# GpSimd's products and sums over 1024 columns issued as four instructions over 256 columns each

## What was changed

Each product, each sum of the scan and each x1a of GpSimd becomes a loop of four instructions over 256 columns, with the semaphore on the last. All waits stay where they were, ahead of the first. The lists in `ORDER` are new for all engines; the items are the same ones. Of them the diff below shows two places: the end of TensorE's list, and the start of GpSimd's.

```diff
@@ -42,202 +42,201 @@
 ORDER = {
     "PE": """
...
-        Ld7/6 Lg9/6 Lu9/6 Ld8/6 Lg10/6 Lu10/6 Ld9/6 Fg0/7 Fu0/7 Ld10/6 Fg1/7 Fu1/7 Fd0/7 Fg2/7 Fd1/7 Fu2/7 Fg3/7 Fu3/7 Fd2/7
...
-        Fd9/7 Fu10/7 Fd10/7 c0/7 c1/7 xa0/7 xa1/7 d0/7 d1/7 Lg0/7 Lu0/7 Lg1/7 Lu1/7 Lg2/7 Ld0/7 Lu2/7 Ld1/7 Lg3/7 Lu3/7
...
+        y0/7 y1/7 c0/6 c1/6 xa0/6 xa1/6 a0/7 a1/7 score/7 d0/6 d1/6 at0/7 Lg0/6 at1/7 Lu0/6 Lg1/6 Lu1/6 Lg2/6 Lu2/6 Ld0/6
+        Ld1/6 Ld2/6 h0/7 h1/7 Fg0/7 Fu0/7 Fg1/7 Fu1/7 Fg2/7 Fd0/7 Fu2/7 Fd1/7 Fg3/7 Fd2/7 Fu3/7 Fg4/7 Fu4/7 Fd3/7 Fg5/7
+        Fd4/7 Fu5/7 Fg6/7 Fu6/7 Fd5/7 Fg7/7 Fd6/7 Fu7/7 Fg8/7 Fu8/7 Fd7/7 Fg9/7 Fd8/7 Fu9/7 Fg10/7 Fu10/7 Fd9/7 Lg3/6 Lu3/6
+        Fd10/7 Lg4/6 Lu4/6 Ld3/6 Lg5/6 Lu5/6 Lg6/6 Lu6/6 Ld4/6 Lg7/6 c0/7 Lu7/6 c1/7 Lg8/6 xa0/7 Lu8/6 xa1/7 Lg9/6 Ld5/6
...
     "POOL": """
-        dbu0/0 dbu1/0 dbu2/0 add0/0 dbu3/0 add1/0 dbu4/0 add2/0 dbu5/0 add3/0 dbu6/0 add4/0 dbu7/0 add5/0 dbu8/0 add6/0
-        add7/0 dbu9/0 add8/0 dbu10/0 add9/0 dbu11/0 dbu12/0 add10/0 dbu13/0 add11/0 dbu14/0 add12/0 dbu15/0 add13/0 dbu0/1
...
+        dbu0/0 dbu1/0 dbu2/0 add0/0 dbu3/0 add1/0 dbu4/0 add2/0 add3/0 dbu5/0 dbu6/0 add4/0 add5/0 dbu7/0 add6/0 dbu8/0
+        add7/0 dbu9/0 dbu10/0 add8/0 dbu11/0 add9/0 dbu12/0 add10/0 dbu13/0 add11/0 dbu14/0 add12/0 dbu15/0 add13/0 dbu0/1
...
@@ -1269,16 +1268,18 @@
                         round_read(pool, "bc", n, s)
                         if k >= 3:
                             pool.wait_ge(acc_done, k - 2)
-                        b_row = bcs[k % 3][:, 0:1, :].broadcast_to([P, KD, T])
-                        nc.gpsimd.tensor_tensor(dBu[k % 3][:, :, :], du[:, :, :], b_row, ALU.mult).then_inc(dbu_ready, 1)
+                        for e in range(KD):
+                            last = nc.gpsimd.tensor_tensor(dBu[k % 3][:, e, :], du[:, e, :], bcs[k % 3][:, 0, :], ALU.mult)
+                        last.then_inc(dbu_ready, 1)
                     elif kind == "add":
                         pool.wait_ge(hc_ready, 2 * k + 2)
                         if n == 0:
                             pool.wait_ge(acc0_ready, s + 1)
                         if k:
                             pool.wait_ge(acc_done, k)
-                        nc.gpsimd.tensor_tensor(acc[:, :, :], acc[:, :, :], dBu[k % 3][:, :, :], ALU.add)\
-                            .then_inc(acc_done, 1)
+                        for e in range(KD):
+                            last = nc.gpsimd.tensor_tensor(acc[:, e, :], acc[:, e, :], dBu[k % 3][:, e, :], ALU.add)
+                        last.then_inc(acc_done, 1)
                     elif kind in ("Fl", "Ll"):
                         c = chunk[kind[0], n, s]
                         m = HCH[n] if kind[0] == "L" else P
@@ -1288,7 +1289,11 @@
                     elif kind == "x1a":
                         pool.wait_ge(a_ready, s + 1)
                         xx = x1[s % 2]
-                        nc.gpsimd.tensor_tensor(xx[:, :, :], xx[:, :, :], a[:, :, :], ALU.add).then_inc(x1a_done, 1)
+                        for e in range(2 * NT):
+                            part = slice(e % 2 * T, (e % 2 + 1) * T)
+                            last = nc.gpsimd.tensor_tensor(xx[:, e // 2, part], xx[:, e // 2, part], a[:, e // 2, part],
+                                                           ALU.add)
+                        last.then_inc(x1a_done, 1)
```

More of the change, by code:

```diff
@@ L49 @@
[L49 to L68, removed]
@@ new lines @@
+        xp0/0 xp1/0 bdt/0 dl0/0 dl1/0 bc0/0 bc1/0 bc2/0 xp0/1 xp1/1 bc3/0 bdt/1 bc4/0 dl0/1 ws0/0 wvo0/0 dl1/1 ws1/0 wvo1/0
+        bc5/0 wvo2/0 bc6/0 wvo3/0 q/1 wvo4/0 k/1 bc7/0 bc8/0 bc9/0 bc10/0 tmean/0 bc11/0 bc12/0 bc13/0 bc14/0 bc15/0 bc0/1
+        bc1/1 e0/1 e1/1 t0/1 e2/1 t1/1 e3/1 bc2/1 t2/1 t3/1 xp0/2 y0/0 xp1/2 y1/0 bdt/2 bc3/1 dl0/2 dl1/2 a0/0 a1/0 bc4/1
+        at0/0 score/0 at1/0 bc5/1 bc6/1 bc7/1 bc8/1 h0/0 h1/0 bc9/1 Fg0/0 Fu0/0 Fg1/0 bc10/1 Fu1/0 Fg2/0 Fu2/0 bc11/1 Fg3/0
+        Fd0/0 Fu3/0 Fd1/0 Fg4/0 bc12/1 Fu4/0 Fd2/0 Fg5/0 Fd3/0 Fu5/0 bc13/1 Fg6/0 Fd4/0 Fu6/0 Fd5/0 Fg7/0 bc14/1 Fu7/0
@@ new lines @@
+        bc15/1 Fg8/0 Fd6/0 Fu8/0 bc0/2 Fg9/0 Fd7/0 Fu9/0 Fg10/0 bc1/2 Fu10/0 Fd8/0 Fd9/0 bc2/2 Fd10/0 bc3/2 y0/1 y1/1 c0/0
+        xp0/3 c1/0 xp1/3 xa0/0 bc4/2 xa1/0 bc5/2 a0/1 a1/1 score/1 d0/0 d1/0 at0/1 Lg0/0 at1/1 bdt/3 Lu0/0 bc6/2 Lg1/0 Lu1/0
+        dl0/3 Lg2/0 dl1/3 Lu2/0 bc7/2 bc8/2 Ld0/0 Lg3/0 Lu3/0 Ld1/0 Lg4/0 Lu4/0 q/3 Lg5/0 k/3 Lu5/0 Ld2/0 Lg6/0 Ld3/0 Lu6/0
+        Ld4/0 Lg7/0 h0/1 Lu7/0 Ld5/0 Lg8/0 Ld6/0 Lu8/0 h1/1 Lg9/0 Ld7/0 Lu9/0 bc9/2 Lg10/0 Ld8/0 Lu10/0 bc10/2 Fg0/1 Ld9/0
+        Fu0/1 bc11/2 Fg1/1 Ld10/0 Fu1/1 bc12/2 Fg2/1 Fd0/1 Fu2/1 Fg3/1 bc13/2 Fu3/1 Fd1/1 Fg4/1 Fd2/1 Fu4/1 bc14/2 Fg5/1
@@ new lines @@
+        Fd3/1 Fu5/1 Fd4/1 Fg6/1 bc15/2 Fu6/1 Fg7/1 bc0/3 Fu7/1 Fd5/1 Fg8/1 Fd6/1 Fu8/1 e0/3 Fg9/1 e1/3 Fu9/1 Fd7/1 Fg10/1
+        Fd8/1 Fu10/1 bc1/3 Fd9/1 bc2/3 Fd10/1 bc3/3 y0/2 y1/2 xp0/4 xp1/4 c0/1 c1/1 bc4/3 xa0/1 bc5/3 xa1/1 bc6/3 t0/3 a0/2
+        e2/3 t1/3 e3/3 a1/2 t2/3 d0/1 t3/3 d1/1 score/2 Lg0/1 at0/2 Lu0/1 bdt/4 Lg1/1 dl0/4 Lu1/1 dl1/4 Lg2/1 Ld0/1 Lu2/1
+        Ld1/1 Lg3/1 at1/2 Lu3/1 bc7/3 Lg4/1 Lu4/1 Ld2/1 Lg5/1 bc8/3 Lu5/1 bc9/3 Lg6/1 Lu6/1 Ld3/1 Lg7/1 Lu7/1 Ld4/1 Lg8/1
+        Lu8/1 Ld5/1 Ld6/1 Lg9/1 h0/2 Lu9/1 Ld7/1 Lg10/1 Ld8/1 Lu10/1 h1/2 bc10/3 Ld9/1 Fg0/2 Ld10/1 Fu0/2 bc11/3 Fg1/2 Fu1/2
@@ new lines @@
+        Fg2/2 Fd0/2 Fu2/2 bc12/3 Fg3/2 Fu3/2 Fd1/2 Fg4/2 Fd2/2 Fu4/2 bc13/3 Fg5/2 Fd3/2 Fu5/2 Fd4/2 Fg6/2 bc14/3 Fu6/2
+        bc15/3 Fg7/2 Fd5/2 Fu7/2 bc0/4 Fg8/2 Fd6/2 Fu8/2 Fg9/2 bc1/4 Fu9/2 Fg10/2 Fd7/2 Fu10/2 Fd8/2 bc2/4 Fd9/2 bc3/4
+        Fd10/2 bc4/4 y0/3 y1/3 xp0/5 xp1/5 c0/2 c1/2 xa0/2 xa1/2 a0/3 a1/3 bc5/4 score/3 d0/2 bdt/5 dl0/5 d1/2 dl1/5 Lg0/2
+        at0/3 Lu0/2 at1/3 Lg1/2 bc6/4 Lu1/2 Ld0/2 Lg2/2 Lu2/2 q/5 Lg3/2 k/5 Lu3/2 Ld1/2 Lg4/2 bc7/4 Lu4/2 Ld2/2 Lg5/2 bc8/4
+        Lu5/2 Ld3/2 Lg6/2 Lu6/2 Ld4/2 Lg7/2 h0/3 Lu7/2 Ld5/2 Lg8/2 Ld6/2 Lu8/2 h1/3 Lg9/2 Ld7/2 Lu9/2 bc9/4 Lg10/2 Ld8/2
@@ new lines @@
+        Lu10/2 bc10/4 Fg0/3 Ld9/2 Fu0/3 Fg1/3 Ld10/2 Fu1/3 bc11/4 Fg2/3 Fd0/3 Fu2/3 bc12/4 Fg3/3 Fu3/3 Fd1/3 Fg4/3 bc13/4
+        Fu4/3 Fd2/3 Fg5/3 Fd3/3 Fu5/3 Fd4/3 Fg6/3 bc14/4 Fu6/3 Fd5/3 Fg7/3 bc15/4 Fu7/3 Fg8/3 Fd6/3 Fu8/3 bc0/5 Fg9/3 bc1/5
+        Fu9/3 e0/5 Fg10/3 e1/5 Fd7/3 Fu10/3 Fd8/3 Fd9/3 bc2/5 Fd10/3 bc3/5 y0/4 y1/4 xp0/6 c0/3 xp1/6 c1/3 bc4/5 xa0/3 bc5/5
+        xa1/3 bc6/5 t0/5 a0/4 e2/5 t1/5 e3/5 a1/4 t2/5 d0/3 t3/5 d1/3 score/4 Lg0/3 at0/4 bdt/6 Lu0/3 dl0/6 Lg1/3 dl1/6
+        Lu1/3 Ld0/3 Lg2/3 at1/4 Lu2/3 bc7/5 Lg3/3 Lu3/3 Lg4/3 Ld1/3 Lu4/3 Ld2/3 Lg5/3 Ld3/3 Lu5/3 Ld4/3 Lg6/3 bc8/5 Lu6/3
@@ new lines @@
+        bc9/5 Lg7/3 Lu7/3 h0/4 h1/4 Lg8/3 Ld5/3 Lu8/3 Lg9/3 Ld6/3 Lu9/3 bc10/5 Lg10/3 Ld7/3 Lu10/3 Ld8/3 Fg0/4 Ld9/3 Fu0/4
+        bc11/5 Fg1/4 Ld10/3 Fu1/4 bc12/5 Fg2/4 Fu2/4 Fd0/4 Fg3/4 Fd1/4 Fu3/4 Fd2/4 Fg4/4 bc13/5 Fu4/4 bc14/5 Fg5/4 Fd3/4
+        Fu5/4 bc15/5 Fg6/4 Fu6/4 Fd4/4 Fg7/4 bc0/6 Fu7/4 Fd5/4 Fg8/4 Fd6/4 Fu8/4 bc1/6 Fg9/4 Fd7/4 Fu9/4 bc2/6 Fg10/4 Fd8/4
+        Fu10/4 bc3/6 Fd9/4 Fd10/4 y0/5 xp0/7 xp1/7 y1/5 bc4/6 c0/4 c1/4 xa0/4 xa1/4 a0/5 a1/5 bc5/6 d0/4 d1/4 bdt/7 Lg0/4
+        dl0/7 Lu0/4 dl1/7 Lg1/4 at0/5 Lu1/4 at1/5 Lg2/4 Ld0/4 Lu2/4 score/5 Lg3/4 Ld1/4 q/7 Lu3/4 k/7 Lg4/4 Ld2/4 Lu4/4
@@ new lines @@
+        bc6/6 Lg5/4 Ld3/4 Lu5/4 h0/5 Lg6/4 h1/5 Lu6/4 bc7/6 Lg7/4 Ld4/4 Lu7/4 Ld5/4 Lg8/4 Ld6/4 Lu8/4 bc8/6 Lg9/4 bc9/6
+        Lu9/4 Ld7/4 Lg10/4 Lu10/4 bc10/6 Fg0/5 Ld8/4 Fu0/5 Ld9/4 Fg1/5 bc11/6 Fu1/5 Ld10/4 Fg2/5 Fu2/5 bc12/6 Fg3/5 Fd0/5
+        Fu3/5 Fd1/5 Fg4/5 Fd2/5 Fu4/5 Fd3/5 Fg5/5 bc13/6 Fu5/5 bc14/6 Fg6/5 Fd4/5 Fu6/5 bc15/6 Fg7/5 Fd5/5 Fu7/5 Fg8/5 bc0/7
+        Fu8/5 Fd6/5 Fg9/5 Fd7/5 Fu9/5 e0/7 Fg10/5 e1/7 Fu10/5 Fd8/5 bc1/7 Fd9/5 Fd10/5 bc2/7 y0/6 y1/6 c0/5 c1/5 bc3/7 xa0/5
+        xa1/5 bc4/7 t0/7 a0/6 e2/7 t1/7 e3/7 a1/6 t2/7 d0/5 t3/7 d1/5 score/6 Lg0/5 at0/6 Lu0/5 at1/6 Lg1/5 Ld0/5 Lu1/5
@@ new lines @@
+        Ld8/7 Lg10/7 Lu10/7 Ld9/7 Ld10/7""",
+    "ACT": """
+        xp0/0 conv0/0 xp1/0 conv1/0 u/0 acc0/0 bdt/0 zroot/0 bdt2/0 dl0/0 dl1/0 bc0/0 sp/0 bc1/0 bc2/0 z/0 exp0.0/0 exp0.1/0
+        xp0/1 conv0/1 xp1/1 exp1.0/0 conv1/1 u/1 exp1.1/0 bc3/0 exp2.0/0 bdt/1 exp2.1/0 bc4/0 bdt2/1 exp3.0/0 dl0/1 exp3.1/0
+        exp4.0/0 wvo0/0 dl1/1 abs0/0 sp/1 abs1/0 cvt0/0 abs2/0 cvt1/0 abs3/0 cvt2/0 wvo1/0 bc5/0 abs4/0 cvt3/0 wvo2/0 abs5/0
+        cvt4/0 bc6/0 cvt5/0 abs6/0 q/1 abs7/0 cvt6/0 wvo3/0 cvt7/0 abs8/0 k/1 wvo4/0 abs9/0 cvt8/0 exp4.1/0 abs10/0 cvt9/0
+        exp5.0/0 abs11/0 cvt10/0 exp5.1/0 abs12/0 cvt11/0 abs13/0 cvt12/0 exp6.0/0 bc7/0 exp6.1/0 abs14/0 bc8/0 abs15/0
+        exp7.0/0 cvt13/0 abs16/0 exp7.1/0 abs17/0 cvt14/0 bc9/0 cvt15/0 exp8.0/0 abs18/0 cvt16/0 exp8.1/0 cvt17/0 bc10/0
+        exp9.0/0 cvt18/0 exp9.1/0 bc11/0 exp10.0/0 exp10.1/0 bc12/0 exp11.0/0 exp11.1/0 bc13/0 exp12.0/0 exp12.1/0 bc14/0
+        exp13.0/0 exp13.1/0 bc15/0 exp14.0/0 exp14.1/0 bc0/1 exp15.0/0 exp15.1/0 bc1/1 exp0.0/1 e0/1 e1/1 t0/1 exp0.1/1 e2/1
```

(54 more changed lines are left out.)

245 lines of the change are left out of this document (83 added, 162 removed).

## What the kernel has to compute

```python
# layer 1: selective scan; state is (channels, 16), one step per token
def step(state, xs):
    d_t, B_t, C_t, u_t = xs
    dA = jnp.exp(d_t[..., None] * A)
    state = state * dA + (d_t * u_t)[..., None] * B_t[:, None, :]
    y_t = jnp.einsum('ben,bn->be', state, C_t)
    return (state, y_t)
...
y = (y + D[None, :, None] * u) * jax.nn.silu(z)
...
    x = x + _L0_xattn_ref(ctx_1024, _layernorm(x, axis=-1), ...)  # the scan, gated by z
    x = x + _L0_ffn_ref(_layernorm(x, axis=-1), ...)   # routed block: norms, wv, wo, gated MLP 512-1408-512
    x = x + _L1_xattn_ref(_layernorm(x, axis=-1), ...) # x times softmax(q k^T), q and k from the context
    x = x + _L1_ffn_ref(_layernorm(x, axis=-1), ...)   # gated MLP 512-1365-512, weights rounded to -s, 0, s
```

## Where the time went without the edit

| What | Value |
|---|---|
| Median of 3 runs (lowest to highest) | 1458.06 us (1454.79 to 1458.66) |
| The profiled execution's own time, and its span | 1459.05 us, 1457.1 us |
| VectorE (DVE) busy | 1172.2 us, 80% |
| TensorE (PE) busy | 1040.1 us, 71% |
| ScalarE (ACT) busy | 808.4 us, 55% |
| GpSimd (POOL) busy | 763.8 us, 52% |
| Granted TensorE clock, mean | 0.824 |
| L974 on DVE, shortest, median and longest of 96 | 470, 476 and 3195 ns |

### Its profile

How to read it: one execution, slowest core, us unless ns; L and a number is a source line. 1 busy time by engine, 2 the same in 40 slices (tenths; PEclk the granted TensorE clock), 3 DMA queues, 4 the chain that set the end, 5 groups by cost and what they waited for, 6 DMA issues and landing times. The chain is left out here.

```text
span 1457.1 us, 17591 instructions
## 1 busy us (share of the span) xinstructions
PE 1040.1 (71%) x5789; PEld 674.5 (46%) x5789; DVE 1172.2 (80%) x1975; ACT 808.4 (55%) x1714; POOL 763.8 (52%) x451
## 2 busy tenths in 40 slices
...
DMA packets 20415, 44.31 MB, mean 30 GB/s; under 512 B 2090, under 2 KB 3626, under 8 KB 20324
## 3 DMA queue, kind: packets, MB, share of 16 engines
...
## 5 line engine op out<-in xcount | busy, mean ns | idle before, releaser
L1280 POOL TENSOR_TENSOR acc<-acc,dBu 128x1024 f32<-128x1024 f32 x128 | 315.0, 2461 | 211.7 <-DVE dBu L952 210.2
L1273 POOL TENSOR_TENSOR dBu<-du,bcs 128x1024 f32<-128x1024 f32 x128 | 308.0, 2411 | 182.6 <-DVE du L1009 99.1
L789 ACT ACTIVATE DA<-delta,negA 128x256 f32<-128x256 f32 x512 | 223.2, 468 | 123.8 <-DVE dBu L952 115.4
L1286 POOL TENSOR_TENSOR arena<-arena 128x256 f16<-128x256 f32 (+1 forms) x176 | 129.3, 735 | 253.9 <-ACT arena L867 253.7
L952 DVE TENSOR_TENSOR dBu<-DA,bcs 128x512 f32<-128x512 f32 x256 | 177.2, 692 | 28.5 <-DVE DA L947 2.3
L947 DVE TENSOR_TENSOR_SCAN DA<-DA,carry,dBu 128x256 f32<-128x256 f32 x256 | 178.2, 742 | 7.4 <-POOL dBu L1273 4.1
L947 DVE TENSOR_TENSOR_SCAN DA<-DA,dBu 128x256 f32<-128x256 f32 x256 | 162.8, 681 | 6.2 <-ACT DA L789 4.7
L1114 DVE SCALAR_TENSOR_TENSOR arena<-arena,GU 128x256 f32<-128x256 f32 (+1 forms) x176 | 72.8, 414 | 79.9 <-ACT arena L861 79.4
L867 ACT ACTIVATE arena<-arena 128x256 f16<-128x256 f32 (+1 forms) x176 | 71.9, 408 | 84.4 <-DVE arena L1118 83.9
L639 PE MATMUL GU<-tT,wg_sb 128*128 128x256 f16 x352 | 98.8, 281 | 18.7 <-DVE arena L1118 11.5
L644 PE MATMUL GU<-arena,w1q 128*128 128x256 f16 (+1 forms) x352 | 89.1, 289 | 17.6 <-DVE arena L1118 13.6
...
## 6 DMA issues: line engine op xcount, KB each, us to landing
...
```

The lines of the kernel that those rows point to most:

```text
L789: last = nc.scalar.activation(dA[j][:, i, :], delta[s % 2][:, e, :], ACT.Exp, scale=negA[:, e * DS + n:e * DS + n + 1])
L1273: nc.gpsimd.tensor_tensor(dBu[k % 3][:, :, :], du[:, :, :], b_row, ALU.mult).then_inc(dbu_ready, 1)
L1280: nc.gpsimd.tensor_tensor(acc[:, :, :], acc[:, :, :], dBu[k % 3][:, :, :], ALU.add)\
L1286: nc.gpsimd.tensor_tensor(pl[c % 3][0:m, :], pb[c % 3][0:m, :], ph[c % 3][0:m, :], ALU.subtract)\
```

## Timing with the edit

Run time went down by 2.8%.

The kernel after the change takes 1415.25 us (median of 4, 1413.03 to 1418.67) against 1457.19 us (median of 4) for the kernel before on the same chip. The ratio is 0.9716, with a 95% interval of 0.969 to 0.9742: 42 us less. The profiled execution has a span of 1414.6 us.

A forecast was written before the change was run, and what follows sets the result against it. The prediction took VectorE, stalled behind GpSimd, as the bound while the scans run. 55 us of stalls gone, less 15 us for longer GpSimd work, plus 5 us in the tail: 45 us off 1458, or 1413 us, range 1370 to 1460.

The forecast's parts named there:

- VectorE bound while scans run, and stalled behind GpSimd: During the scans VectorE is the bound, 143.13 of 160 us busy, standing still inside instructions until GpSimd's present one ends.
- Half of the stalls gone, 55 us: Over VectorE's groups, some 110 us of stalls estimated; 256-column pieces were to remove half, 55 us.
- the two lines that it was drawn from: Source lines L974 (mean 718 ns, median 476, about 23 us over 96) and L1166, basis of the 110 us estimate.
- trains of VectorE instructions gain little: On VectorE, trains of stalling instructions gain little from shorter pieces, since each may meet the next GpSimd piece.
- GpSimd 130 us longer, 15 us of it charged: Four pieces take 2.95 us against 2.46, 264 times; most falls in GpSimd's idle time, 15 us charged for later MLP pieces.
- The tail, 5 us from TensorE's list: After 1380 us, part of block 6's last MLP behind block 7's routed MLP fills TensorE's norm and transpose gaps: 5 us.
- "At most about 0.7 us" for a single stall: A single VectorE instruction waits only for the rest of one 256-column GpSimd piece, at most about 0.7 us, not 2.5.
- The way to a slower kernel that the prediction named: VectorE's trains meet piece after piece, stalls stay 110 us, GpSimd delays products and sums: about 1485 us; slower, chance 0.17.

## Looking back

### Why the prediction was right, and which step of it missed

The main cause of the 42 us: while the scans run, VectorE sets the pace, and it stands still inside an instruction until a GpSimd instruction that is under way has ended. With quarters of 256 columns these stalls fell from 131 to 79 us, and the new lists kept most of that from turning into idle time. With the new lists and whole products the kernel took 1444.83 us, with quarters 1415.25: under these lists the pieces are worth 30 us, and VectorE is busy 48 us less up to the last scan and idle 20 us more. The remaining 12 us came with the lists alone, 10 of them behind the last scan. TensorE's granted clock doesn't explain the gain: its mean was 0.836 in the kernel after, and 0.838 in the slowest kernel of all, the quarters under the lists of before.

- **VectorE bound while scans run, and stalled behind GpSimd: right under the new lists.** Busy time less stalls is 977 to 985 us up to the last scan in every kernel, so what differs is stalls and idle time. Instructions with both inputs in SBUF, `tensor_scalar` and one small copy stall; the scans, which read `dA` from PSUM, never do: 659 to 699 ns without a carry, in both kernels. The Trainium skill, page SBUF — State Buffer, section "Who interferes with whom", has a VectorE instruction with two SBUF inputs contend with a GpSimd instruction that reads SBUF, and one with at most one such input, outside the two-port modes, not. The trace agrees: the scan's product with the row of C, whose other input lies in PSUM, takes 690 to 694 ns in the kernel after, with GpSimd busy for 63% of the span. Under the lists of before, time freed on VectorE did not shorten the kernel: with quarters and a wait of GpSimd in the middle of each product and sum, VectorE was busy 50 us less, and the last scan ended 8 us later.
- **Half of the stalls gone, 55 us: right in size, by two misses that cancel.** The stalls were 131 us, not the estimated 110, of which the two lines that it was drawn from hold only 34; and 40% of them went, not half: 52 us. A `tensor_scalar` of 0.49 us that took 2.37 us behind a whole product took 0.86 us behind a quarter. That trains of VectorE instructions gain little fits the count: 100 stalls of 1.31 us on average became 169 of 0.47.
- **GpSimd 130 us longer, 15 us of it charged: the sizes were met, the reason was not enough.** GpSimd got 130.5 us longer (its products and sums some 140 us longer, the MLPs' low halves 9 us shorter), and VectorE's idle time rose by 20 us. Four pieces keep GpSimd busy for 2.97 us, near the 2.95 that the prediction took from another instruction's mean of 737 ns; that is luck in part, as this mean holds that instruction's own waits (its median is 671 ns, a quarter's 724). The charge was argued from GpSimd's idle time alone: under the lists of before GpSimd with whole products has about as much idle time up to the last scan as under the new ones (538 and 542 us), and there the quarters added 28 us to VectorE's idle time and made the kernel slower, 1467.92 us. So the order of the lists decides whether the pieces pay, and the prediction gave the lists a share in the tail alone.
- **The tail, 5 us from TensorE's list: right in what it named, too small in all.** It gave 10 us, shown by the kernel with the new lists and whole products, whose rest behind the last scan is 172 us against 182. TensorE's idle time there fell from 33.9 us to 28.2, which is the gap filling that was forecast. Its busy time fell as well, from 148.1 to 143.9 us, at a granted clock of 0.90 instead of 0.88; why the clock rose was not found.
- **"At most about 0.7 us" for a single stall: wrong.** This is the step that failed. A VectorE instruction doesn't always get in between two GpSimd instructions that follow each other without a gap. In the kernel after, 135 stalls began in a GpSimd instruction that another one followed at once: 118 ended right behind it, 13 one instruction later, and 4 only behind the fourth or fifth, counted from the one in which they began, with up to 3.12 us lost. With quarters under the lists of before, seven were passed over by six to thirteen instructions, 35 us in all. The way to a slower kernel that the prediction named had stalls that stay at 110 us, late products and 1485 us; with the quarters under the lists of before the stalls were 114 us, the scans waited 20.5 us for products instead of 5.3, and the kernel took 1468 us. But what kept the stalls up was in part another thing than was named: not only trains of VectorE instructions that meet piece after piece, but trains of GpSimd pieces that pass over a single VectorE instruction.

The new lists hide the price of the pieces; which of their moves does it was not separated. GpSimd's list can't be exchanged alone: the new one has a product (`dbu10/1`) ahead of an MLP piece (`Fl0/0`), while TensorE's old one has the matmuls that need this piece (`Fd0/0`) ahead of the copied row that the product needs (`bc10/1`), so that each would wait for the other.
